# Second layer of a graph network: node windows of 128 instead of 64, and one product per tile of edges instead of two halves

## What was changed

A window now has 128 nodes: `to_node` is 128 wide, and one product per tile puts all 385 columns into one PSUM bank. `total` holds 50 blocks of 128 nodes with 385 columns each instead of 99 blocks of 64 rows in two halves, and every addition into it has 385 columns. The rounds of `more` follow only where a pair spans 128 nodes or more. The three values of the edge harmonics stay where they were, in free columns of the PSUM banks of the weights. `node2` makes three transposes and three products per tile instead of four and eight, and the vector products come before the last 32 scalar ones in `val`. Constants of masks and shifts follow, and the tables made ahead of the layer lose three steps.

```diff
@@ -44,10 +44,7 @@
 MSG_COLS = ((0, 160), (160, 288), (288, 384), (384, 544), (544, 672))
 PAIRS = NG_PAD // 2
 SUM = CS + 3 * CV + 3 * CS + CV
-HALF = SUM // 2
-HALF1 = HALF + 1
-WIN = 64
-NB1 = NODES_PAD // WIN
+SUM1 = SUM + 1
 
 
 class Chain:
...
@@ -456,7 +449,7 @@
     layer0(nc, ctx, A, locals())
     node1(nc, ctx, A, locals())
     lx.close()
-    total = sb("total", [P, NB1 + 1, HALF1])
+    total = sb("total", [P, NT + 1, SUM1])
     layer1(nc, ctx, A, locals())
     node2(nc, ctx, A, locals(), out)
 
...
@@ -484,8 +477,8 @@
         c = CS + 1 + CV * x
         out.append((CS + CV * x, v[64:96, :], c))
         for part in range(2):
-            out.append((HALF + CS * x + 32 * part, v[32 * part:32 * part + 32, :], c))
-    k = D
+            out.append((D + CS * x + 32 * part, v[32 * part:32 * part + 32, :], c))
+    k = D + 3 * CS
     out += [(k, s[64:96, :], 0), (k, a[64:96, :], CS)]
     return out
 
...
@@ -1359,7 +1352,7 @@
     with ExitStack() as sx:
         def tmp(name, shape, dt=F32):
             return sx.enter_context(nc.sbuf_tensor(name, shape, dt))
-        val = [tmp(f"val{i}", [P, TILES, 2 * HALF1]) for i in range(4)]
+        val = [tmp(f"val{i}", [P, TILES, SUM1]) for i in range(4)]
         slot0 = tmp("slot0", [P, NG_PAD * TILES])
         low = tmp("low", [P, PAIRS])
         low_ring = tmp("low_ring", [P, PAIRS])
...
@@ -1454,8 +1441,8 @@
         hid = [tmp(f"hid{i}", [P, 256]) for i in range(2)]
         pre = tmp("pre", [P, TILES, 320])
         along = tmp("along1", [P, TILES, 3, CV])
-        to_node = [tmp(f"to_node1{i}", [P, TILES, WIN]) for i in range(2)]
-        to_more = pre[:].rearrange("p t c -> p (t c)")[:, 0:2 * TILES * WIN].rearrange("p (t n) -> p t n", n=WIN)
+        to_node = [tmp(f"to_node1{i}", [P, TILES, P]) for i in range(2)]
+        to_more = pre[:].rearrange("p t c -> p (t c)")[:, 0:2 * TILES * P].rearrange("p (t n) -> p t n", n=P)
         rel = tmp("rel1", [P, 2, TILES])
         near = tmp("near", [P, 2, TILES])
         past = tmp("past", [P, 2, TILES])
...
@@ -1463,13 +1450,13 @@
         raw = [psum[0][:, 512 * i:512 * i + 256] for i in range(2)]
         weights = [psum[1 + i][:].rearrange("p (t c) -> p t c", t=TILES) for i in range(2)]
         y_near = [w[:, :, 192:195].unsqueeze(3) for w in weights]
-        win = [psum[3][:, 512 * i:512 * i + HALF1] for i in range(2)]
+        win = [psum[3][:, 512 * i:512 * i + SUM1] for i in range(2)]
 
         def tile_dst(g, n):
             return bass.ds(g * TILES, n * TILES)
 
         def mark_of(eng, q):
-            return eng.value_load(marks[0:1, at_pair(q)], min_val=0, max_val=2 ** 14 - 1)
+            return eng.value_load(marks[0:1, at_pair(q)], min_val=0, max_val=2 ** 12 - 1)
 
         with nc.Block() as block:
             @block.sync
...
@@ -1549,12 +1536,6 @@
                                                 K["w_fc2"][r, :], start=True, stop=True)
                     last.then_inc(s["weight"], 1)
 
-                def add_tile(half, nodes, k, t, start, stop):
-                    for side in range(2):
-                        last = nc.tensor.matmul(win[half][WIN * side:WIN * side + WIN, :], nodes,
-                                                val[k][:, t, HALF1 * side:HALF1 * side + HALF1], start=start, stop=stop)
-                    return last
-
                 def sum_window(i, k):
                     g, q = i * 4 + k, i * 2 + k // 2
                     if k % 2 == 0 and not (isinstance(q, int) and q < 2):
...
@@ -1562,7 +1543,8 @@
                     pe.wait_ge(s["product"], g + 1)
                     pe.wait_ge(s["by_y0"], g + 1)
                     for t in range(TILES):
-                        last = add_tile(k // 2, to_node[k % 2][:, t, :], k, t, k % 2 == 0 and t == 0, k % 2 == 1 and t == TILES - 1)
+                        last = nc.tensor.matmul(win[k // 2], to_node[k % 2][:, t, :], val[k][:, t, :],
+                                                start=k % 2 == 0 and t == 0, stop=k % 2 == 1 and t == TILES - 1)
                     last.then_inc(s["window_sum"], 1)
 
                 def more_of(i, k, count):
...
@@ -1572,7 +1554,8 @@
                         with pe.Fori(first, end) as w:
                             pe.wait_ge(s["more_masks"], w + 1)
                             for t in range(2 * TILES):
-                                last = add_tile(half, to_more[:, t, :], 2 * half + t // TILES, t % TILES, t == 0, t == 2 * TILES - 1)
+                                last = nc.tensor.matmul(win[half], to_more[:, t, :], val[2 * half + t // TILES][:, t % TILES, :],
+                                                        start=t == 0, stop=t == 2 * TILES - 1)
                             last.then_inc(s["more_sum"], 1)
                             wait_apart(pe, s["more_added"], w + 1, s["tick_p"])
                     more_of_pair(pe, more_from, q, count, body)
...
@@ -1651,8 +1634,8 @@
                     early = isinstance(g, int) and g < 2
                     if not early:
                         dve.wait_ge(s["window_sum"], g - 1)
-                    dve.tensor_tensor(to_node[k % 2][:], iota_row[:, 0:WIN].unsqueeze(1).broadcast_to([P, TILES, WIN]),
-                                      slot0[:, tile_dst(g, 1)].unsqueeze(2).broadcast_to([P, TILES, WIN]), ALU.is_equal)
+                    dve.tensor_tensor(to_node[k % 2][:], iota_row[:].unsqueeze(1).broadcast_to([P, TILES, P]),
+                                      slot0[:, tile_dst(g, 1)].unsqueeze(2).broadcast_to([P, TILES, P]), ALU.is_equal)
                     w, e, o = weights[k % 2], got[k], pre
                     dve.wait_ge(s["y_near"], g + 1)
                     dve.wait_ge(s[f"got{k}"], i * 64 + 64)
...
@@ -1675,14 +1658,14 @@
                     dve.wait_ge(s["along"], g * 3 + 1)
                     dve.tensor_tensor(along[:, :, 0, :], along[:, :, 0, :], along[:, :, 1, :], ALU.add).then_inc(s["along"], 1)
                     dve.wait_ge(s["first_half"], g + 1)
-                    dve.tensor_tensor(val[k][:, :, HALF1:HALF1 + HALF].rearrange("p t (x c) -> p t x c", x=3),
+                    dve.tensor_tensor(val[k][:, :, D:D + 3 * CS].rearrange("p t (x c) -> p t x c", x=3),
                                       o[:, :, D:D + CS].unsqueeze(2).broadcast_to([P, TILES, 3, CS]),
                                       y.broadcast_to([P, TILES, 3, CS]), ALU.mult)
                     mark = mark_of(dve, i * 2 + k // 2 - 1) if merging else None
                     dve.wait_ge(s["along"], g * 3 + 2)
                     dve.tensor_tensor(along[:, :, 0, :], along[:, :, 0, :], along[:, :, 2, :], ALU.add).then_inc(s["along"], 1)
                     dve.wait_ge(s["along"], g * 3 + 3)
-                    dve.tensor_tensor(val[k][:, :, D:HALF], along[:, :, 0, :], w[:, :, 160:192], ALU.mult).then_inc(s["product"], 1)
+                    dve.tensor_tensor(val[k][:, :, D + 3 * CS:SUM], along[:, :, 0, :], w[:, :, 160:192], ALU.mult).then_inc(s["product"], 1)
                     return mark
 
                 def add_window(half, q, row):
...
@@ -1694,7 +1677,7 @@
 
                 def merge(i, k, y0_done, mark):
                     q, half = i * 2 + k // 2, k // 2
-                    row, count = nc.s_assert_within(mark & 127, 0, NB1 - 1), mark >> 7
+                    row, count = nc.s_assert_within(mark & 63, 0, NT - 1), mark >> 6
                     dve.wait_ge(s["window_sum"], q * 2 + 2)
                     if not (isinstance(q, int) and q == 0):
                         dve.wait_ge(s["merged"], q)
...
@@ -1708,25 +1691,25 @@
 
                 def more(half, q, row, first, w, y0_done):
                     done = w * 8
-                    nth = nc.s_assert_within(w - first + 1, 0, 127)
+                    nth = nc.s_assert_within(w - first + 1, 0, 63)
 
                     def settled(instruction, n):
                         instruction.then_inc(s["more_step"], 1)
                         dve.wait_ge(s["more_step"], done + n)
                     settled(dve.tensor_scalar(rel[:], idx_all[:, bass.ds(q * 2, 2), TILES:2 * TILES], low[:, at_pair(q)],
                                               steps[:, bass.ds(nth, 1)], ALU.subtract, ALU.subtract), 1)
-                    settled(dve.tensor_scalar(near[:], rel[:], float(WIN), None, ALU.is_lt), 2)
+                    settled(dve.tensor_scalar(near[:], rel[:], float(P), None, ALU.is_lt), 2)
                     settled(dve.scalar_tensor_tensor(near[:], rel[:], 0.0, near[:], ALU.is_ge, ALU.mult), 3)
                     settled(dve.tensor_scalar(rel[:], rel[:], low_ring[:, at_pair(q)], None, ALU.add), 4)
-                    settled(dve.tensor_scalar(past[:], rel[:], float(WIN), -float(WIN), ALU.is_ge, ALU.mult), 5)
+                    settled(dve.tensor_scalar(past[:], rel[:], float(P), -float(P), ALU.is_ge, ALU.mult), 5)
                     settled(dve.tensor_tensor(rel[:], rel[:], past[:], ALU.add), 6)
```

(73 more changed lines are left out.)

## The computation

```python
h = silu(edge_scalars @ (Wfc1 / sqrt(16))); w = h @ (Wfc2 / sqrt(64))      # 192 per edge
w0, w1, w2, w3 = w[:, :64], w[:, 64:128], w[:, 128:160], w[:, 160:192]
f0, f1 = x0 @ Wl1_0 * a * inv8, einsum('num,uv->nvm', x1, Wl1_1) * a * inv32
e0, e1 = f0[edge_src], f1[edge_src]
mid0 = w0 * e0 * sh0
mid1 = w3 * einsum('eum,em->eu', e1, sh1) / sqrt(3.0)
mid2 = w1[:, :, None] * e0[:, :, None] * sh1[:, None, :]
mid3 = w2[:, :, None] * e1 * sh0[:, :, None]
n0, n1, n2, n3 = smean(mid0), smean(mid1), smean(mid2), smean(mid3)        # by edge_dst
scal, vec = concat([n0, n1]), concat([n2, n3])
alpha = scal @ Wa * a * inv96
conv = concat([scal @ Wl2_s * a * inv96, einsum('num,uv->nvm', vec, Wl2_v) * a * inv96])
return x + sc + alpha * conv
```

## Where the time went without the edit

| what | us |
| --- | --- |
| median of 3 (lowest, highest) | 8528.56 (8527.09, 8533.22) |
| profiled execution, its own time | 8514.73 |
| its span | 8512.9 |

### One profiled run, no edit

One profiled execution on the slowest core, in us unless ns is written; L12 is line 12 of the kernel. 1 busy time (PEld: TensorE's weight loads), 2 busy tenths in 40 slices (PEclk: granted clock), 3 DMA queues, 4 the chain that ended last, 5 costly groups with the idle time before them and its releaser, 6 DMA issues. The chain is left out here.

```text
span 8512.9 us, 227004 instructions
## 1 busy us (share of the span) xinstructions
PE 7405.5 (87%) x64208; PEld 5777.4 (68%) x64209; DVE 7059.3 (83%) x17670; ACT 3333.5 (39%) x8767; POOL 5792.0 (68%) x5894
## 2 busy tenths in 40 slices
PE   2599999999999999999999999878867777777777
PEld 1478888888888888888888888766644444444445
DVE  4599999999999999999999999766448888888885
ACT  1244444444444444444444444333223333333333
POOL 0477777777777777777777777654007777777772
PEclk8699999999999999999999999989657777777778
DMA  4344444444444444444444444322003333333331
GB/s 51 78 101 101 103 102 101 101 102 101 102 101 101 103 101 102 100 102 102 102 101 103 101 102 101 86 66 61 9 17 74 73 73 74 74 73 73 74 73 43
DMA packets 616628, 725.62 MB, mean 85 GB/s; under 512 B 284132, under 2 KB 390884, under 8 KB 616573
## 3 DMA queue, kind: packets, MB, share of 16 engines
q0 software_dynamic: 225408, 385.00, 21.0%
q1 hardware_dynamic: 391165, 339.92, 15.8%
HBM read 708.40 MB, written 16.06 MB: 85 GB/s over the span
## 5 line engine op out<-in xcount | busy, mean ns | idle before, releaser
L785 PE MATMUL bank_pair<-w_msg,blocks 128*128 128x160 f32 (+2 forms) x15640 | 2078.5, 288 | 89.2 <-DVE blocks L1037 53.4
L785 PEld LDWEIGHTS bank_pair<-w_msg,blocks 128*128 128x128 f32 x15640 | 1972.4, 192 | 180.9 <-DVE blocks L1037 180.6
L727 POOL DMA_INDIRECT got_src<-src_tab,idx x1564 | 1615.8, 1033 | 659.3 <-POOL idx L721 358.5
L1518 POOL DMA_INDIRECT gotf<-f_tab,idx x1568 | 1513.6, 965 | 518.3 <-issue 379.6
L727 POOL DMA_INDIRECT got_dst<-dst_tab,idx x1564 | 1493.5, 955 | 529.1 <-issue 484.0
L809 PEld LDWEIGHTS bank_pair<-weights_t,product 128*128 128x128 f32 x12896 | 1495.2, 194 | 309.3 <-issue 294.9
L809 PE MATMUL bank_pair<-weights_t,product 128*128 128x128 f32 x12896 | 1572.0, 281 | 8.9 <-ACT weights_t L939 8.2
L774 PE MATMUL bank_pair<-edge,w_edge 64*128 64x512 f32 x3128 | 884.8, 642 | 10.5 <-DVE blocks L1037 10.5
L1548 PE MATMUL bank_pair<-w_fc,hid 64*128 64x192 f32 x3136 | 452.9, 415 | 444.8 <-DVE val L1685 436.2
L1554 PE MATMUL bank_pair<-val,to_node 128*64 128x193 f32 x6272 | 830.5, 423 | 2.9 <-DVE total L1692 1.7
L946 ACT ACTIVATE rl<-bank_pair 128x256 f32<-128x256 f32 x391 | 150.2, 384 | 1739.6 <-PE bank_pair L785 1739.6
(11 more groups left out here) (286 smaller groups left out, 11882.9 us busy)
## 6 DMA issues: line engine op xcount, KB each, us to landing
rbf<-in_rbf SPq DMA_DIRECT2D x391, 256.0 KB
dst_bc<-in_dst_rows SPq DMA_DIRECT2D x391, 256.0 KB
y<-in_y SPq DMA_DIRECT2D x391, 128.0 KB
y<-in_y SPq DMA_DIRECT2D x391, 96.0 KB
gotf<-f_tab,idx POOLq DMA_INDIRECT x1568
got_src<-src_tab,idx POOLq DMA_INDIRECT x1564
got_dst<-dst_tab,idx POOLq DMA_INDIRECT x1564
rbf<-in_rbf SPq DMA_DIRECT2D x392, 32.0 KB
```

Of the source, the lines that this page charges most:

```text
L727: pool.indirect_dma_start(out=buf[slot][:, t, :], out_offset=None, in_=table[:, :], in_offset=bass.IndirectOffsetOnAxis(ap=idx[slot][:, c: ...
L785: return nc.tensor.matmul(to, blocks[rows, k, P * t:P * t + P], w_msg[rows, c0:c1], start=start, stop=stop)
L1518: pool.indirect_dma_start(out=got[k][:, t, :], out_offset=None, in_=f_tab[:, :], in_offset=bass.IndirectOffsetOnAxis(ap=idx[k][:, t:t + 1] ...
```

## Forecast, written ahead of the run

The prediction took GpSimd's gathers to bound the second layer and TensorE the last stage; 8528.6 - 32 (layer end) - 25 (last stage) gave about 8470 us, range 8445 to 8560.

## Measured

The edit hardly moved the run time (+0.31%).

Over 42 runs of each kernel the median went from 8533.47 to 8563.36 us. The ratio is 1.0031, 95% interval 1.0025 to 1.0037: slower by 0.3%, some 26 us by the ratio and 30 us by the medians, just past the upper end of the forecast range and on the other side of the time before. The profiled execution took 8531.2 us, with a span of 8529.4. Now and then an execution of any of these kernels is more than 1.5% longer; the ratios leave such executions out.

A forecast was written before the change was run, and what follows sets the result against it.

The forecast's parts named there:

- GpSimd sets the pace at 5.06 us per group, and VectorE and TensorE fit under it: Second layer: four gathers per 512-edge group take 5.06 us; VectorE would need 4.85 us, TensorE about 4.3 at full clock.
- the price of a gather, 966 ns: Second layer: each GpSimd gather put at 966 ns with some 300 ns of issue between, four per group.
- The granted clock falls no more: TensorE, second layer: drops of the clock to 0.50 should nearly vanish with TensorE 85% busy.
- The reading that falls came after stretches of 4 us with 1.7 to 1.9 us of work: TensorE, second layer: the clock fell to 0.50 after 4 us stretches with TensorE busy only 1.7 to 1.9 us.
- twice 1.53 us: TensorE, second layer: one 385-column product should take twice as long as side-by-side halves, 1.53 us per group at clock 1.00.
- The rival put forward as the strongest: Clock still drops, a group takes 8.1 us on TensorE; one pair in ten ends near 8700 us; slower overall 0.16.
- The further rounds at the end go, 32 us: End of second layer: no pair spans too many nodes, so rounds stopping VectorE and TensorE some 10 us go; 32 us earlier.
- The last stage gets 25 us shorter: Last stage, bound by TensorE: three full products and three transposes per tile should save about 25 us.
- the forecast 57: Whole kernel: the saving forecast from two terms, 32 us at the layer's end and 25 us in the last stage.

## Looking back

### Why the prediction was wrong

**The main cause.** The kernel became slower because the comparison that builds the table from edges to nodes got twice as long, and a gather that GpSimd starts while this comparison runs is held until it ends. In the trace of the changed kernel 382 gathers, about one in each group of four, started under a comparison and took 1.242 us, where all others took 0.948; before, 282 did, under one half as long, at 1.041 us. GpSimd issues one gather after the other, 0.30 us apart, and sets the pace of the layer, so the held time goes straight to the end: the stretch from first to last gather grew by 84.7 us, and the held time by 85.8 (31.0 to 116.8 us). With the comparison reading one of its two inputs from PSUM, the same width and the same 0.68 us long, no gather was held under it and the changed kernel took 8450.1 us instead of 8563.4. With the wide comparison put alone into the old kernel, this went from 8531.4 to 8577.7 us. How often a gather starts under the comparison depends on phase as well: one in four in the changed kernel (382), some 290 in the old kernel with the wide comparison. What set it was not tried.

**What holds the gather.** The comparison has both inputs in SBUF. The operations of VectorE that read one input from PSUM, some longer (0.94 us), left the gathers at 0.948 us. In the old kernel with the slot numbers in PSUM 257 gathers started under the comparison, and none took more than 0.963 us. A small addition with both inputs in SBUF does hold them: in the changed kernel with the slots in PSUM, 176 gathers under it took 1.00 us. That agrees with the Trainium skill, "SBUF — State Buffer", section "Who interferes with whom": a VectorE instruction with two SBUF inputs contends with a GpSimd instruction that reads SBUF. The same section reports that `tensor_tensor` was not seen to stall a DMA issued from GpSimd, and gives as an inference that `tensor_tensor` takes only the shared read interface, while making descriptors needs the write interface; here, with indirect gathers, it stalls them, 1.242 against 0.948 us, and the measurement decides. Which step inside the gather needs the port, no run here shows. A comparison that starts while a gather runs costs it nothing: before, 136 started 0.1 us or more into a gather, and these gathers took 0.949 us on average. Only a start under the comparison does.

**GpSimd sets the pace at 5.06 us per group, and VectorE and TensorE fit under it.** The bottleneck was named rightly and the others did fit: with the gathers free the changed kernel ran at 5.02 us per group. The step that failed is that the price of a gather, 966 ns, was carried over as a constant; it measured 1021 ns, and the group 5.30 us. The sum asked how long each engine works and not what one does to the other. The listing's mean of 966 ns before hid two kinds of gathers, 0.948 and up to 1.20 us, and the timeline before already had a gather of 1.23 us that started under a comparison of 512 elements in one of the further rounds. Missing in the sum: +86 us.

**The granted clock falls no more.** Right. Before, the clock swung between 0.50 and 1.00; after, it was 1.00 in every stretch of 200 us between 6600 and 8400 us. The reading that falls came after stretches of 4 us with 1.7 to 1.9 us of work was a little narrow: one came after a stretch with 2.17 us (7252 to 7256 us). The runs do not separate the longer products from their smaller gaps as the reason why the falls went. One full product per tile took 2.86 us per group, where twice 1.53 us had been put. The rival put forward as the strongest, a clock that falls while the products are twice as long, did not occur; held gathers were not among the rivals.

**The further rounds at the end go, 32 us.** Right: five such rounds are in the trace before and none after, and from the last gather to the last addition it was 44.7 us before and 14.7 after, 30.0 less (10 to 12 had been put for the time after).

**The last stage gets 25 us shorter.** Right in direction and cause, a little small: it was 31.0 us, 98.6 to 67.5: the products went from 64.5 to 49.8 us busy and the transposes from 31.9 to 24.4, which is 22 us; the other 9 us are time between them that shrank too.

With both gains, 61 us in the traces, and the held gathers, 86 us, the sum gives +25; the medians differ by 30. The two traces include 7 us saved ahead of the layer, hence their difference of 16.5 us. With the slot numbers in PSUM in both kernels, the change is worth 54 us (8504.5 to 8450.1), close to the forecast 57: the gains had been priced well, and the failure is the one missing term.

### What to carry to other kernels

Where GpSimd issues the transfers that set the pace, look at each VectorE operation with both inputs in SBUF: its length can be paid a second time by GpSimd, even if VectorE has time to spare. Moving the smaller input, here four numbers per partition and group, into free PSUM columns took this away at no cost to VectorE, for one small copy more per group on ScalarE, whose busy time went from 3328 to 3362 us. And sort the durations of the bottleneck's instructions by what ran when they started, before a mean is used as their price.

### What the runs showed of the hardware

- A held gather is longer by the rest of the comparison less about 0.13 us. With 0.40 to 0.45 us left it took 0.27 to 0.32 us more (269 gathers of the changed kernel), with 0.20 to 0.25 left 0.07 to 0.12 more (55 in the kernel before), and with less than 0.10 left nothing (53 in the kernel before).
- The hold has an order. Where a gather and a comparison started within 0.04 us of each other, the gather took its 0.948 us and the comparison was the longer one: 0.468 us on average in 19 cases before, against 0.418 for those that started inside a running gather. On the average of all its runs the comparison shows nothing of this (685 ns beside 680 with one input in PSUM).
- Held time is never regained here: between two gathers GpSimd was idle for 0.30 to 0.32 us throughout the changed kernel, and before too but for two gaps of 1.9 and 2.1 us.
- Longer products came with a higher clock. From 6600 to 8200 us TensorE was busy for 78% of the time at a mean granted clock of 0.77 before, and for 81% at 1.00 after; its longest gap between products was 2.3 us before and 1.1 after.
